# Segment attention on 56 columns and 73 keys, values of two batches at once, straight rounds, K in two pieces

### What does this kernel compute?

```python
pooled = rms_norm(mem_out.mean(axis=1), mem_pool_norm_w)
mem_tok = jnp.broadcast_to((pooled @ to_mem_tokens_w)[:, None, :], (b, NM, DIM))   # 16 equal rows
_, k_c, v_c = jnp.split(mem_tok @ to_qkv_w, 3, axis=-1)
k_extra, v_extra = (split_heads(k_c), split_heads(v_c))
q, k = (rope(q), rope(k))
kf = jnp.concatenate([k_extra, pm, k], axis=2)
vf = jnp.concatenate([v_extra, pm, v], axis=2)
scores = jnp.einsum('bhid,bhjd->bhij', q, kf) * DH ** (-0.5)
probs = jax.nn.softmax(jnp.where(mask[None, None], scores, -1e+30), axis=-1)
x = x + jnp.einsum('bhij,bhjd->bhid', probs, vf).transpose(0, 2, 1, 3).reshape(b, n, -1) @ to_out_w
a, g = jnp.split(rms_norm(x, ff_norm_w) @ ff_w1 + ff_b1, 2, axis=-1)
x = x + jax.nn.silu(g) * a @ ff_w2 + ff_b2
```

### Which lines change?

Each batch keeps its 56 columns through rotation, keys and values; the 16 equal memory keys become one key. The memory column of `xm` is multiplied by 16, so that the one value counts 16 times, and the denominator adds 15 times that key's exponential. Two batches, padded to 64 columns each, go through one values matmul. The copy `xm_now` and the loop over rounds are gone: the rounds are written out with constant indices. One step of the gate moves from VectorE to ScalarE. In cross-attention, K is made in two pieces of 200 and 300 columns in place of three.

```diff
-NK1 = TP + PREFIX
+NK1 = T + 1 + PREFIX - NM
-            KEYS = {0: ((0, 0),), 1: ((0, 1), (0, 2)), 2: ((1, 0), (1, 1)), 3: ((1, 2), (2, 0)), 4: ((2, 1), (2, 2))}
+            KEYS = {0: ((0, 0),), 1: ((0, 1),), 2: ((1, 0),), 3: ((1, 1), (2, 0)), 4: ((2, 1),)}
-            KEYS_CUT = (0, 168, 334, 500)
+            KEYS_CUT = ((0, 200, 500), (0, 300, 500), (0, 200, 500))
-                                lo, hi = KEYS_CUT[part], KEYS_CUT[part + 1]
+                                lo, hi = KEYS_CUT[u][part], KEYS_CUT[u][part + 1]
-            NKM = TP + NM
+            NKM = T + 1
-            xm = sb3("xm", [128, B, NKM])
-            xm_now = sb3("xm_now", [128, NB, NKM])
+            xm = sb3("xm", [128, B, TP])
-            turn_a = [sb3(f"turn_a{n}", [128, NB, TP]) for n in range(NTURN)]
-            turn_b = [sb3(f"turn_b{n}", [128, NB, TP]) for n in range(NTURN)]
+            turn_a = [sb3(f"turn_a{n}", [128, NB, T]) for n in range(NTURN)]
+            turn_b = [sb3(f"turn_b{n}", [128, NB, T]) for n in range(NTURN)]
-                emit(0, False, True)
-                with eng.Fori(0, NIT - 1) as n:
-                    emit(n + 1, True, True)
-                emit(NIT, True, False)
+                for i in range(NIT + 1):
+                    emit(i, i > 0, i < NIT)
+                    nc.gpsimd.memset(q1[:].rearrange("p j (b t) -> p (j b) t", t=TP)[:, :, T:TP], 0.0).then_inc(persist_ready, 1)
...
-                            dst = k1[:, j, :, 0:TP] if kind else q1[:, j, :].rearrange("p (b t) -> p b t", t=TP)
+                            dst = k1[:, j, :, 0:T] if kind else q1[:, j, :].rearrange("p (b t) -> p b t", t=TP)[:, :, 0:T]
-                        def values1(b):
+                        def values1(u):
+                            rows = xm[:, NB * i + 2 * u:NB * i + 2 * u + 2, :].rearrange("p b t -> p (b t)")
...
-                                nc.tensor.matmul(ps_c[0:NKM, 512 * half:512 * half + 512], xm_now[:, b, :],
+                                nc.tensor.matmul(ps_c[:, 512 * half:512 * half + 512], rows,
                                                  w_v1[:, 512 * half:512 * half + 512], start=True, stop=True
                                                  ).then_inc(R["v_done"], 1)
...
-                                nc.tensor.matmul(banks[n % 4], w_qk1[:, kind, 128 * j:128 * j + 128],
-                                                 xm_now[:, :, 0:TP], start=True, stop=True).then_inc(R["turn_done"], 1)
-                                if n % 2 == 1:
-                                    values1(n // 2)
+                                nc.tensor.matmul(banks[n % 4][:, 0:NB * T], w_qk1[:, kind, 128 * j:128 * j + 128],
+                                                 xm[:, NB * i:NB * i + NB, 0:T], start=True, stop=True).then_inc(R["turn_done"], 1)
+                                if n % 4 == 3:
+                                    values1(n // 4)
...
-                        if attention:
-                            nc.scalar.copy(xm_now[:], xm[:].rearrange("p (i b) k -> p i b k", b=NB)[:, i, :, :]
-                                           ).then_inc(R["xm_ready"], 1)
+                                for b2 in range(2):
+                                    ins = nc.scalar.copy(v1[0:NKM, 2 * u + b2, 512 * half:512 * half + 512],
+                                                         ps_c[64 * b2:64 * b2 + NKM, 512 * half:512 * half + 512])
+                                ins.then_inc(R["v_ready"], 1)
...
+                                wait("gate_tanh", m + 1, -1)
+                                nc.scalar.activation(gate_e[:, m, :], gate_e[:, m, :], ACT.Identity,
+                                                     bias=half_one[:, 0:1], scale=0.5).then_inc(R["gate_half"], 1)
...
-                    nc.vector.tensor_copy(xm[:, :, TP:NKM], mem_t[:].unsqueeze(2).broadcast_to([128, B, NM])).then_inc(mem_dve, 1)
+                    nc.vector.tensor_scalar(xm[:, :, T:NKM], mem_t[:].unsqueeze(2), float(NM), None, ALU.mult).then_inc(mem_dve, 1)
...
-                            if part == 0:
-                                wait("gate_tanh", m + 1, -1)
-                                mlp_link(nc.vector.tensor_scalar(g, g, 1.0, 0.5, ALU.add, ALU.mult))
-                            else:
+                            if part == 1:
+                                wait("gate_half", m + 1, -1)
...
+                            link(nc.vector.scalar_tensor_tensor(s1_sum[:, u, :], s1[u][:, :, T], float(NM - 1), s1_sum[:, u, :],
+                                                                ALU.mult, ALU.add))
                             nc.vector.reciprocal(s1_sum[:, u, :], s1_sum[:, u, :]).then_inc(R["sum_ready"], 1)
```

More of the change, by code:

```diff
@@ L50, in constants @@
     causal1 = np.zeros((128, NK1), np.float32)
-    causal1[:, :TP] = np.where(later, -1e30, 0.0)
+    causal1[:, :T] = np.where(later, -1e30, 0.0)[:, :T]
     d = p % D1
@@ L804, in emit @@
                                         wait("k_read", 2, 1)
-                                lo, hi = KEYS_CUT[part], KEYS_CUT[part + 1]
+                                lo, hi = KEYS_CUT[u][part], KEYS_CUT[u][part + 1]
                                 last = nc.tensor.matmul(ring_of(b, u)[:, lo:hi], w_kv[:, 0:128],
                                                         xs_t[:, 500 * u + lo:500 * u + hi], start=True, stop=True)
-                                if part == 2:
+                                if part == 1:
                                     last.then_inc(Q["k_done"], 1)
@@ L996, in program @@
             ms_all = sb3("ms_all", [128, 3, NPAIR + 1])
-            xm = sb3("xm", [128, B, NKM])
-            xm_now = sb3("xm_now", [128, NB, NKM])
+            xm = sb3("xm", [128, B, TP])
+            half_one = sb3("half_one", [128, 1])
             st1 = sb3("st1", [128, U, 6])
@@ L1018, in program @@
             y = sb3("y", [128, U, C])
-            per3 = dict(turn_done=16, turn_read=16, sines=16, rotated=16, v_done=2 * NB, v_ready=2 * NB, s_done=2 * U,
+            per3 = dict(turn_done=16, turn_read=16, sines=16, rotated=16, v_done=NB, v_ready=NB, s_done=2 * U,
                         s_read=U, s_top=U, s_copied=U, s_shifted=U, e_ready=U, sum_ready=U, e_normal=U, et_done=2 * U,
-                        et_ready=2 * U, o_done=2 * U, o_ready=2 * U, up_done=3, gate_tanh=3, up_ready=3,
+                        et_ready=2 * U, o_done=2 * U, o_ready=2 * U, up_done=3, gate_tanh=3, gate_half=3, up_ready=3,
                         out_done=U)
-            names = ["xm_ready", "h_ready", "hn_ready", "ht_done", "ht_ready", "down_done", "y_ready", *per3]
+            names = ["h_ready", "hn_ready", "ht_done", "ht_ready", "down_done", "y_ready", *per3]
             R = {n: sem("segment_" + n) for n in names}
@@ L1031, in program @@
             head_pe, head_act, head_dve = sem("head_pe"), sem("head_act"), sem("head_dve")
-            NTAIL, NMAIN = 2 + 2 + 11 + 3 * 2 + 1, 1 + U + U
+            NTAIL, NMAIN = 2 + 2 + 11 + 3 + 1, 1 + U + 2 * U
             UP_AT, HT_AT, DOWN_AT = (4, 8, 12), 3, 15
@@ L1071, in _ @@
                     sp.sem_inc(stored, 1)
-                    with sp.Fori(0, NIT) as i:
+                    for i in range(NIT):
                         sp.wait_ge(R["y_ready"], i + 1)
@@ L1083, in _ @@
                                           ).then_inc(persist_ready, 1)
+                    pool.wait_ge(head_pe, 8)
+                    nc.gpsimd.memset(q1[:].rearrange("p j (b t) -> p (j b) t", t=TP)[:, :, T:TP], 0.0).then_inc(persist_ready, 1)
                     def emit(i, mlp, attention):
@@ L1091, in emit @@
                             kind, j = slice_of(n)
-                            dst = k1[:, j, :, 0:TP] if kind else q1[:, j, :].rearrange("p (b t) -> p b t", t=TP)
+                            dst = k1[:, j, :, 0:T] if kind else q1[:, j, :].rearrange("p (b t) -> p b t", t=TP)[:, :, 0:T]
                             a, b = turn_a[n % NTURN], turn_b[n % NTURN]
-                            nc.gpsimd.tensor_tensor(b[:], b[:], sin.unsqueeze(1).broadcast_to([128, NB, TP]), ALU.mult
+                            nc.gpsimd.tensor_tensor(b[:], b[:], sin[:, 0:T].unsqueeze(1).broadcast_to([128, NB, T]), ALU.mult
                                                     ).then_inc(R["sines"], 1)
@@ L1148, in emit @@
                         wait = waiter3(pe, i)
-                        def values1(b):
+                        def values1(u):
+                            rows = xm[:, NB * i + 2 * u:NB * i + 2 * u + 2, :].rearrange("p b t -> p (b t)")
                             for half in range(2):
-                                if 2 * b + half >= 2:
-                                    wait("v_ready", 2 * b + half - 1)
-                                    alone(pe)
-                                nc.tensor.matmul(ps_c[0:NKM, 512 * half:512 * half + 512], xm_now[:, b, :],
+                                if u > 0:
```

(32 more changed lines are left out.)

### What did one profiled run look like?

The page is one execution under the profiler, slowest core; times in us unless marked ns, Lnnn a source line. Parts: engine busy times, 40 slices in busy tenths (PEclk is TensorE's granted clock), DMA queues, the critical chain, the costliest instruction groups (busy, mean ns, idle before and its releaser), DMA issues. The chain is left out here.

```text
span 1378.7 us, 39386 instructions
## 1 busy us (share of the span) xinstructions
PE 1194.6 (87%) x16236; PEld 821.0 (60%) x16236; DVE 956.0 (69%) x1736; ACT 747.2 (54%) x1021; POOL 889.0 (64%) x1226
## 2 busy tenths in 40 slices
PE   3888856899999999999999999996587979879774
PEld 2555534577777777777777777764435537356472
DVE  6777764878777777878787778773564673855733
ACT  1333332577777777777777777776125325343150
POOL 2455639887878787878788787820096483973840
PEclk9999965999999999999999999999798999989995
DMA  7100003322323232323232232110000000000000
GB/s 178 57 0 0 0 4 128 98 93 80 112 74 116 71 109 82 108 74 111 76 109 84 88 105 81 49 57 2 16 0 2 1 8 2 0 7 0 7 0 7
DMA packets 70387, 75.72 MB, mean 55 GB/s; under 512 B 21308, under 2 KB 64956, under 8 KB 70108
## 3 DMA queue, kind: packets, MB, share of 16 engines
q1 hardware_dynamic: 70236, 73.58, 17.1%
HBM read 32.91 MB, written 0.92 MB: 25 GB/s over the span
## 5 line engine op out<-in xcount | busy, mean ns | idle before, releaser
L928 DVE TENSOR_REDUCE tops_sb<-ps_b 112x2 f32<-112x1000 f32 x384 | 460.4, 1199 | 158.0 <-PE ps_b L778 151.7
L874 ACT ACTIVATE probs_sb<-ps_a 128x896 f32<-128x896 f32 x352 | 322.6, 916 | 116.3 <-PE ps_a L759 116.3
L750 PE MATMUL ps_d<-probs_sb,values_sb 128*32 128x112 f32 x6144 | 226.8, 265 | 1.0 <-ACT probs_sb L874 1.0
L778 PE MATMUL ps_b<-keys_sb,queries_sb 64*112 64x500 f16 x768 | 164.3, 419 | 17.3 <-DVE tops_sb L928 10.8
L217 POOL TENSOR_SCALAR context_sb<-context_sb,ln_sb 125x128 f32<-125x128 f32 x384 | 166.1, 448 | 7.6 <-POOL ln_sb L235 7.5
L750 PEld LDWEIGHTS ps_d<-probs_sb,values_sb 128*32 128x32 f32 x6144 | 134.1, 109 | 40.2 <-issue 6.7
L759 PEld LDWEIGHTS ps_a<-queries_sb,keys_sb 64*128 64x128 f16 x3072 | 124.5, 102 | 49.4 <-ACT probs_sb L874 9.0
L1094 POOL TENSOR_TENSOR turn_b_sb<-turn_b_sb,const_sb 128x512 f32<-128x512 f32 x64 | 83.0, 1297 | 97.8 <-DVE turn_b_sb L1429 97.8
L759 PE MATMUL ps_a<-queries_sb,keys_sb 64*128 64x112 f16 x3072 | 140.2, 209 | 6.2 <-ACT probs_sb L874 6.0
L806 PE MATMUL ps_c<-xs_t_sb,w_kv_sb 128*128 128x166 f32 (+1 forms) x576 | 127.6, 342 | 0.0
L815 PE MATMUL ps_c<-w_kv_sb,xs_t_sb 128*128 128x128 f32 x768 | 120.9, 295 | 5.4 <-ACT k_rows_sb L891 5.4
(11 more groups left out here) (255 smaller groups left out, 2088.8 us busy)
## 6 DMA issues: line engine op xcount, KB each, us to landing
keys_sb<-k_split_sb SPq DMA_DIRECT2D x288, 125.0 KB, 2.5
context_sb<-in_ctx SPq DMA_DIRECT2D x32, 750.0 KB
queries_sb<-q_split_sb SPq DMA_DIRECT2D x24, 112.0 KB, 5.6
keys_sb<-in_ones SPq DMA_DIRECT2D x3, 375.0 KB, 4.7
w_qk_sb<-in_w_qkv SPq DMA_DIRECT2D x1, 1024.0 KB, 11.2
queries_sb<-shift_sb SPq DMA_DIRECT2D x64, 1.8 KB
x_all_sb<-in_x SPq DMA_DIRECT2D x2, 448.0 KB
queries_sb<-in_zeros SPq DMA_DIRECT2D x8, 112.0 KB, 5.6
```

Source lines behind the costliest of these rows:

```text
L750: last = nc.tensor.matmul(o_bank[32 * (g % 4):32 * (g % 4) + 32, 112 * (g // 4):112 * (g // 4) + 112], values[r][:, k, g, :], probs[k % 2] ...
L778: last = nc.tensor.matmul(ps_b[0:2 * T, 512 * e:512 * e + 500], queries_of(b + d, e, g), keys[(r + d) % 3][64 * e:64 * e + 64, g, 500 * u: ...
L874: nc.scalar.activation(probs[s % 2][:].rearrange("p (e n) -> p e n", e=2), halves(ps_a[:, :]), ACT.Exp).then_inc(Q["probs_ready"], 1)
L928: nc.vector.tensor_reduce(tops[(b + d) % 2][:, :, n // 3, n % 3], ps_b[0:2 * T, :].rearrange("p (e n) -> p e n", e=2)[:, :, 0:500], axis=A ...
```

### What were the times without the change?

| what | value |
| --- | --- |
| time, median of 3 runs | 1387.75 us (1380.58 to 1388.18) |
| profiled execution: time, span | 1380.5 us, 1378.7 us |
| busy share of PE, DVE, ACT, POOL | 87%, 69%, 54%, 64% |
| mean granted TensorE clock | 0.944 |
| the chain's first GpSimd rotation of the second, third and fourth round | at 1086.11, 1173.45 and 1262.29 us |
| the chain's last output projection (L1271), and its length | at 1335.86 us, 7.36 us |

### What was predicted before the run?

The scan and maximum loop bounds cross-attention, the GpSimd and VectorE chain the segment stage. About 9.5 us a round, 38 us for four, less 3 us for cross stage and tail, takes 1387.75 to 1352 us, range 1338 to 1366.

### Faster or slower?

The kernel now needs 3.0% less time.

The changed kernel takes 1342.78 us (median of 4 runs, 1340.77 to 1345.08) beside 1384.16 us for the kernel before (4 runs, 1380.2 to 1388.18): a ratio of 0.9701, with a 95% interval of 0.9661 to 0.9742. The profiled executions have spans of 1343.3 and 1378.7 us, 35.4 us apart.

What follows compares the result with a forecast made beforehand.

Steps and rivals of the forecast that it cites:

- narrower tiles in the segment stage: Segment stage, chain through GpSimd and VectorE: about 9.5 us saved a round, 38 us for four rounds.
- 3 us off for the end and cross-attention: Deduction from the gain for the cross stage (0 to 3 us slower over 32 batches) and the tail's longer ACT gate.
- Cross-attention gains nothing: Cross-attention: scan and maximum set the step, TensorE has slack, fewer K matmuls widen it; 0 to 3 us slower.
- The rotation: Segment stage, GpSimd: slice operations of 1.305 and 1.308 us lose an eighth at 56 of 64 columns, 5.2 us a round.
- Maxima and softmax: Segment stage, 73 of 96 keys: nine maxima and subtractions 2.0 us less, about half hidden by rotation; 3.0 us behind them.
- The key copy and the gate: Segment stage: the one-column key copy and the gate step leaving VectorE give another 0.5 us or so.
- Slower through the clock: Cross-attention's four lightened K steps a batch: clock falls to 1.2 GHz, scan's 0.46 us doubles, 59 us, about 1412 us.

### Why was the prediction right?

The forecast was 1352 us, 36 us below the kernel before, by narrower tiles in the segment stage (38 us for four rounds, 3 us off for the end and cross-attention). It came to 1342.8 us, 41.4 us below the kernel before between medians of four runs and 35.4 us between the two profiled executions, which are the slowest of four of the changed kernel (1345.1 us) and one of the two quickest of the kernel before (1380.6 us).

**The main cause** is the narrower work of the segment stage: 56 in place of 64 columns a batch in the rotation, 73 in place of 96 keys behind it, and a side effect of the narrower mask, a cheaper place of the operands of the rotation's multiplication. With all of that put back (and K in three pieces; only the keys' last addition stayed narrow), and with the straight rounds, the paired values, the dropped copies and the gate step on ScalarE kept, the kernel took 1379.4 us, 0.998 of the 1385.9 us of the kernel before, and the stage 380.2 us where it takes 379.8 us before and 341.4 us in the changed kernel. One at a time, the wide rotation put back cost 12.1 us of the stage, the 96 keys 13.2 us, the old place 6.4 us. These figures hold TensorE's granted clock too, which changes between executions in two places, the down projections of the feed-forward part and the end behind the last output projection. Without those two, the stage takes 332 us before, 326 us with all of it put back and 293 us in the changed kernel: 33 of 39 us are the narrower work and the place, and at most 6 us the other edits and the keys' addition. There the single parts cost 10.5, 13.6 and 8.2 us.

**Cross-attention gains nothing: right.** The prediction read TensorE's 0.18 us wait for the maximum as slack, so that fewer K matmuls would only widen it. They did: the wait became 0.41 us. The stage ends at 998.9 us before and 999.5 us after, and with K alone back in three pieces at 996.2 us, beside 995.6 to 996.2 us for three other variants that kept two pieces. In detail the steps did move: those with one piece went from 1.83 to 1.76 us, the one with 500 columns from 1.83 to 1.95 us. The 0.07 us show that the scan and its maximum alone did not set the step, as the prediction had it. Over a batch the fuller steps gave nearly all of it back: 22.51 us in place of 22.53 us, about 0.5 us over all batches.

**The rotation: the mechanism right, the size too small.** The prediction scaled both GpSimd operations by 56/64, 5.2 us a round. From one multiplication to the next, a slice took 2.57 us before and takes 2.15 us now (mean of the first round, undisturbed by other work), 16 x 0.42 = 6.7 us a round. Scaled by columns it would be 2.25 us. The step that failed is the assumption that the multiplication's time depends on the columns alone. Its time in four kernels that differ in width and in the place of the sines in the table of constants (23 columns further back is the old place):

| multiplication, mean us | old place | new place |
| --- | --- | --- |
| 512 columns | 1.27 | 1.09 |
| 448 columns | 1.13 | 0.98 |

Columns are worth 0.11 to 0.14 us, the place 0.15 to 0.18 us. By the Trainium skill ("Perfetto Trace Analysis", the section on the GPSIMD engine instruction) the span of a GpSimd operation in a profile is unreliable, and the spacing of starts is to be used. Here the spacings agree with the spans: 2.15 us a slice with the new place and 2.30 us with the old one, 0.15 us apart as in the spans.

**How much of the rotation counts: near the forecast, in part by luck.** In the rounds with a feed-forward part the chain leaves the rotation before its last slices, for the gate and the down projection. So the down projection of the second round began 5.45 us earlier (26.90 us after the first rotation, 32.35 us before), and not 6.7 us. With the narrowing and the place put back and the gate step left on ScalarE it began at 31.06 us, so 4.2 us of it are the rotation's. The prediction's 5.2 us thus hold two errors that nearly cancel: a slice gained more than it said, and fewer slices count. Up to its first maximum the second round saved only 3.98 us, since the down projection took 4.57 us in place of 2.94 us (granted clock 0.63 and 1.00); the third and fourth round, where it took 4.57 us before as well, saved 5.59 and 5.73 us. In the first round all 16 slices are on the chain, and it saved the most, 10.2 us.

**Maxima and softmax: the right place, somewhat oversized.** The prediction took 24% off everything that runs over keys: 2.0 us for nine VectorE operations, of which the rotation beside them was to hide half, and 3.0 us behind them, 4.0 us counted. A maximum went from 0.952 to 0.760 us, 20% (an estimate from these two times is that 0.15 us of it don't go with the width). Eight operations saved 1.54 us, of which the rotation hid nothing in the second round, since all eight stood on the chain. From there to the first transpose the second round saved 1.60 us, and to the projection 0.48 us more: 3.6 us in all.

**The key copy and the gate: about right.** From the projection to the next round's first rotation the second round saved 0.82 us, beside 0.5 us forecast; the key copy went from 0.69 to 0.15 us. The gate step on ScalarE was expected to lengthen the end, with cross-attention by 3 us: behind the last output projection the kernel took 37.3 and 35.7 us in two executions, and 35.5 us before.

**The sum.** The four rounds (the last with the end) saved 10.2, 8.4, 9.9 and 7.5 us, 36.0 us, where the forecast had 38 less 3 us. That it is so close is partly luck: the multiplication's cheaper place, which nobody forecast, made up for the oversized softmax and for the lower granted clock of the second round's down projection.

**Slower through the clock: not where the prediction feared it.** It feared that the lightened K steps would let the granted clock fall to 1.2 GHz, at 59 us. From 470 to 945 us, within the steps of cross-attention, the granted clock was 1.00 before and after, and the scan's matmuls took 0.42 us in both. It was lower behind the last scan, from 945 to 998 us: 0.84 before and 0.71 after, and the first rotation followed the last scan's maximum after 53.6 and 54.4 us. Other executions had 0.87 there and took 51.2 to 51.8 us, with two pieces of K as with three, so the change of K doesn't explain it. What the clock depends on there stays open.

### What carries over to other kernels?

When a chain runs through engines whose time goes by elements, count the elements that the result never uses, the padding columns and the equal keys, and take each operation's time from its rows; what lies beside the chain (copies, matmuls of an engine that waits, a loop's index) can be removed with little effect on the end. TensorE, which waited 0.18 us a step for VectorE, gained next to nothing from less work of its own (22.51 us in place of 22.53 us a batch). After a change of widths compare each row with its elements: a row that falls out of line here pointed to some 8 us of the stage that nobody had aimed at, and that could go again with the next change of the layout. Before the costs of single edits are added up, set apart the pieces whose time follows the granted clock: here two sums that stood 7.1 us apart, 31.7 us singly and 38.8 us together, agree within 1.1 us without them.

### What did the runs show of the hardware that was not expected?

- GpSimd's multiplication of one tile by a broadcast operand took 1.13 us or 0.98 us on the same 448 columns, with a difference of only 23 unused columns of 4 bytes ahead of the operand and of the tiles behind it; on 512 columns it was 1.27 or 1.09 us. The addition of two tiles without the broadcast operand stayed at 1.13 us (keys) in both places. What in the place matters stays open.
- The same 24 matmuls of the down projection took 2.94, 4.57 or 5.49 us, with granted clocks of 1.00, 0.63 and 0.50. Two executions of the changed kernel differed there by 1.5 us in the same round.
- A VectorE operation on 16 elements, the new term of the denominator, took 0.32 to 1.66 us (median 0.84). The timeline of the changed kernel (start, us, engine, line, operation) shows what it waits for:

```profile
1124.42 2.14 POOL L1101 TENSOR_TENSOR s_sb<-s_sb,s_sum_sb 128x1168 f32<-128x1168 f32 x1
...
1124.94 1.66 DVE L1450 SCALAR_TENSOR_TENSOR s_sum_sb<-s_sb,s_sum_sb 128x16 f32<-128x16 f32 x1
...
1126.63 0.25 DVE L1452 RECIPROCAL s_sum_sb<-s_sum_sb 128x16 f32<-128x16 f32 x1
...
1126.96 2.14 POOL L1101 TENSOR_TENSOR s_sb<-s_sb,s_sum_sb 128x1168 f32<-128x1168 f32 x1 [0.40 <-DVE s_sum_sb L1452]
...
1128.15 0.99 DVE L1450 SCALAR_TENSOR_TENSOR s_sum_sb<-s_sb,s_sum_sb 128x16 f32<-128x16 f32 x1
```

Both executions shown end within 0.05 us of the end of the GpSimd operation that was running when they began (1126.60 after 1126.56, 1129.14 after 1129.10). The Trainium skill ("SBUF — State Buffer", the section "Who interferes with whom") says that a VectorE instruction with two SBUF inputs contends with a GpSimd instruction that reads SBUF, and that the later one waits until the other is done; the trace agrees. It costs little here, since the transposes and weighted sums behind it are limited by TensorE, which was busy for all of the 17.6 us from 1123.4 to 1141.0 us.
